# Placing part of the edge sort without loops, result tables kept apart, and node passes over two blocks at a time

### What does this kernel compute?

```python
edge_index = jnp.stack([src, dst])
x = _layernorm(x + attention_by_source(x, edge_index, node_vec, ...))      # L0: 8 heads, leaky relu, exp, segment sums over src
x = _layernorm(x + spect(x, edge_index, edge_weight1, ...))                # L1, below
x = _layernorm(x + transformer(x, edge_index, ...))                        # L2: attention over dst with self loops, norm, gelu FFN, norm
x = _layernorm(x + sage(x, src, dst, ...))                                 # L3, below

def spect(x, ...):                     # twice: conv1, conv2
    conv = segment_sum(edge_attr * x[src], dst) @ w + b
    h = relu(lin(x, fc11) + conv + lin(x, fc12) * lin(x, fc13))

def sage_conv(h, src, dst, Ws, Wn, b): # three times, with relu and a residual between
    summed = segment_sum(h[src], dst)
    deg = segment_sum(ones, dst)
    return h @ Ws.T + (summed / maximum(deg, 1.0)[:, None]) @ Wn.T + b
```

### What was edited?

In the placing half of the sort every engine's 49 blocks are written out instead of a loop of four (or two) blocks. The copies of keys and rows into small tiles (`key_now`, `cargo`) go; the ranking and the scatter read `payload` itself. Ranking moves in between the look-ups. In both halves the reciprocal root of the norm moves from GpSimd (add, power) to a square root on ScalarE and a reciprocal on VectorE, and in the order of VectorE the offset comes after the one-hots. The normalisation and its store come one block later.

The inverse degrees stay in SBUF as one column per tile instead of going to memory; the sage layers no longer load them as broadcast lines. VectorE's product with them (`average`) goes, and ScalarE scales while it copies the edge result, in four pieces of 128 columns.

Conv2 and sage2, whose results nothing gathers, store the dense part into a table `products` and the edge part into a table `by_target`, with rows of 512 bytes that follow each other, in place of `pair`. Layer0 clears `by_target` as a third table. `node_pass` loads both tables, its other operand and its results for two node blocks per DMA (8 rows of 512 bytes per partition); its computation still goes by single blocks, unrolled by 8.

```diff
+def all_blocks(blocks, body, unroll):
+    for b in range(blocks):
         body(b, b % unroll, b // unroll)
...
# sort, VectorE
+                dve.reciprocal(rstd[:, q, :], root[:, q, :]).then_inc(rstd_done, 1)
+                dve.wait_ge(rstd_done, m + 1)
                 dve.scalar_tensor_tensor(offset[:, q, :], mv[:, q, :, 0], -1.0, rstd[:, q, :], ALU.mult, ALU.mult).then_inc(offset_done, 1)
...
             def counting(b, s, turn):
+                two_slots(count)(b, s, turn)
                 beside(find_offset, 1, False)(b, s, turn)
-                two_slots(count)(b, s, turn)
                 beside(statistics, 0, False)(b, s, turn)
...
-                dve.tensor_copy(key_now[w][:, s, :], k.payload[w][:, bass.ds(b * TB, TB), 0]).then_inc(keys_staged[w], 1)
-
-            def rank_block(w, b, s, turn):
...
             def place_block(b, s4, turn4):
                 s, turn = s4 % 2, turn4 * 2 + s4 // 2
-                beside(find_offset, 1, True)(b, s4, turn4)
                 for w in BOTH:
                     prepare(w, b, s, turn)
+                beside(find_offset, 1, True)(b, s4, turn4)
+                beside(statistics, 0, True)(b, s4, turn4)
                 for w in BOTH:
-                    rank_block(w, b, s, turn)
...
                 for j in range(TB):
                     for w in BOTH:
+                        dve.scalar_tensor_tensor(junk2[:, w, j, :], key_row[w][:, s, j * P:(j + 1) * P], k.payload[w][:, b * TB + j, 0:1], k.before[:, :],
+                                                 ALU.is_equal, ALU.mult, accum_out=rank[w][:, s, j:j + 1]).then_inc(ranked[w], 1)
+                    for w in BOTH:
                         dve.wait_ge(looked[w], b * TB + (j + 1))
                         dve.scalar_tensor_tensor(junk[:, w, j, :], look[w][:, j % 2, 0:NCOL], 1.0, oh_col[w][:, s, j, :],
                                                  ALU.mult, ALU.mult, accum_out=found[w][:, s, j:j + 1]).then_inc(found_ok[w], 1)
...
-                    dve.tensor_copy(cargo[w][:, s, :, :], k.payload[w][:, bass.ds(b * TB, TB), :]).then_inc(cargo_ready[w], 1)
-            run_blocks(dve, EDGE_BLOCKS, place_block, 4)
+            all_blocks(EDGE_BLOCKS, place_block, 4)
...
# sort, TensorE, ScalarE, GpSimd
-            run_blocks(pe, EDGE_BLOCKS, place_block)
+            all_blocks(EDGE_BLOCKS, place_block, 2)
...
+            def find_root(m, q, t):
+                act.wait_ge(aggr_done, m * TB + TB)
+                act.activation(root[:, q, :], mv[:, q, :, 1], ACT.Sqrt, bias=k.eps[:, 0:1]).then_inc(root_done, 1)
...
-                    beside(normalise(j), 1, True)(b, s, turn)
-                beside(keep_nv, 0, True)(b, s, turn)
-            run_blocks(act, EDGE_BLOCKS, keep, 4)
+                    if j == 1:
+                        beside(find_root, 0, True)(b, s, turn)
+                        beside(keep_nv, 0, True)(b, s, turn)
+                    beside(normalise(j), 2, True)(b, s, turn)
+            all_blocks(EDGE_BLOCKS, keep, 4)
...
-                pool.tensor_tensor(shifted[:, q, :], mv[:, q, :, 1], k.eps[:, :], ALU.add).then_inc(shift_done, 1)
-                pool.wait_ge(shift_done, m + 1)
-                pool.tensor_tensor(rstd[:, q, :], shifted[:, q, :], k.neg_half[:, :], ALU.pow).then_inc(rstd_done, 1)
...
-                                                in_=cargo[w][:, s, j, :], in_offset=None).then_inc(sent[w][s], 16)
-            run_blocks(pool, EDGE_BLOCKS, placing, 4)
+                                                in_=k.payload[w][:, b * TB + j, :], in_offset=None).then_inc(sent[w][s], 16)
+            all_blocks(EDGE_BLOCKS, send, 2)
...
# layer0
-                for pair in k.pair:
-                    sp.dma_start(pair[bass.ds(b * PART, PART), D:2 * D].rearrange("(p r) c -> p r c", p=P),
+                for rows in (k.pair[0][:, D:2 * D], k.pair[1][:, D:2 * D], k.apart[1]):
+                    sp.dma_start(rows[bass.ds(b * PART, PART), :].rearrange("(p r) c -> p r c", p=P),
...
# layer
-        total = ps("p_total", [P, 2, 512]) if mean else sb("total", [P, 2, BLK])
+        total = sb("total", [P, 2, BLK])
...
-        halves = pair.rearrange("r (h c) -> (r h) c", h=2)
+        ends, at_ends = (pair[1], k.at_end[1]) if apart else (pair.rearrange("r (h c) -> (r h) c", h=2), k.at_pair)
...
-                sp.dma_start(scale[:, s, :], as_row(line[cols]).to_broadcast([P, BLK])).then_inc(lines_in[s], 16)
+                if not mean:
+                    sp.dma_start(scale[:, s, :], as_row(k.weight_dram[1][cols]).to_broadcast([P, BLK])).then_inc(lines_in[s], 16)
...
-                sp.dma_start(block_rows(pair, n)[:, :, 0:D], yo[:, q % 4, :].rearrange("p (j c) -> p j c", j=TB)).then_inc(stored[q % 4], 16)
+                sp.dma_start(block_rows(pair[0], n) if apart else block_rows(pair, n)[:, :, 0:D], yo[:, q % 4, :].rearrange("p (j c) -> p j c", j=TB)).then_inc(stored[q % 4], 16)
...
-                act.copy(y[:, s, :], p_y[:, :]).then_inc(y_ready, 1)
+                if mean:
+                    for j in range(TB):
+                        cols = slice(j * D, (j + 1) * D)
+                        ins = act.activation(y[:, s, cols], p_y[:, cols], ACT.Identity, scale=k.inv[:, bass.ds(b * TB + j, 1)])
+                else:
+                    ins = act.copy(y[:, s, :], p_y[:, :])
+                ins.then_inc(y_ready, 1)
...
-                dve.tensor_tensor(avg[:, s % 2, :], total[:, s % 2, :], scale[:, s, :], ALU.mult).then_inc(avg_done, 1)
...
# node_pass
+        def rows_of(table, m):
+            return table[bass.ds(m * BIG_BLK, BIG_BLK), :].rearrange("(p j) c -> p j c", j=2 * TB)
...
-                sp.dma_start(a[:, s, :].rearrange("p (j c) -> p j c", j=TB), block_rows(a_table, b)).then_inc(a_in[s], 16)
+                for i in range(2):
+                    sp.dma_start(by_row(a[:, q, i, :]), rows_of(pair[i], m)).then_inc(a_in[q], 16)
...
+            def store_u(m, q, turn):
+                sp.wait_ge(u_done, m * 2 + 2)
+                store_pair(m, store, xn[:, q, :], u_stored[q])
...
# build
-        layer(nc, k, "conv2", pair0, True, True, False, k.W["conv2"], ("gated", 2), pair0, None, pair1)
-        node_pass(nc, k, "value", pair1, paired=True, relu_plus=k.x1, store=k.x2, dense=(k.W["Wvo"], col("bo")), target=k.sums)
+        layer(nc, k, "conv2", pair0, True, True, False, k.W["conv2"], ("gated", 2), pair0, None, k.apart)
+        node_pass(nc, k, "value", k.apart, relu_plus=k.x1, store=k.x2, dense=(k.W["Wvo"], col("bo")), target=k.sums)
...
-        layer(nc, k, "sage2", pair1, True, True, True, k.W["Wn2T"], ("linear", k.W["Ws2T"], col("b2_3"), False), pair1, k.x3, pair0)
-        node_pass(nc, k, "last", pair0, paired=True, store=out)
+        layer(nc, k, "sage2", pair1, True, True, True, k.W["Wn2T"], ("linear", k.W["Ws2T"], col("b2_3"), False), pair1, k.x3, k.apart)
+        node_pass(nc, k, "last", k.apart, store=out)
```

More of the change, by code:

```diff
@@ L292, in sort_edges @@
         stats, mv = sb("stats", [P, 4, TB, 6]), sb("mv", [P, 4, TB, 2])
-        shifted, rstd, offset = (sb(n, [P, 4, TB]) for n in ("shifted", "rstd", "offset"))
+        root, rstd, offset = (sb(n, [P, 4, TB]) for n in ("root", "rstd", "offset"))
         total = [ps(f"total{w}", [P, 512]) for w in BOTH]
@@ L304, in sort_edges @@
         rows_in = [[sem(f"rows_in{w}{s}") for s in range(2)] for w in BOTH]
-        keys_staged, ranked, cargo_ready = two("keys_staged"), two("ranked"), two("cargo_ready")
+        ranked, place_ready = two("ranked"), two("place_ready")
         sent = [[sem(f"sent{w}{s}") for s in range(2)] for w in BOTH]
@@ L308, in sort_edges @@
         x_in, stored = ([sem(f"{n}{q}") for q in range(4)] for n in ("x_in", "stored"))
-        stats_done, aggr_done, shift_done, rstd_done, offset_done, xn_done = (
-            sem(n) for n in ("stats_done", "aggr_done", "shift_done", "rstd_done", "offset_done", "xn_done"))
+        stats_done, aggr_done, root_done, rstd_done, offset_done, xn_done = (
+            sem(n) for n in ("stats_done", "aggr_done", "root_done", "rstd_done", "offset_done", "xn_done"))
         block = nc.Block()
@@ L372, in placing @@
                 beside(load_x, 0, True)(b, s, turn)
-                beside(store_x, 2, True)(b, s, turn)
+                beside(store_x, 3, True)(b, s, turn)
             run_blocks(sp, EDGE_BLOCKS, counting, 4)
-            run_blocks(sp, EDGE_BLOCKS, placing, 4)
-            finish_nodes(store_x, 2)
+            all_blocks(EDGE_BLOCKS, placing, 4)
+            finish_nodes(store_x, 3)
             for q in range(4):
@@ L400, in statistics @@
                 if later(m, 4):
-                    dve.wait_ge(xn_done, m - 3)
+                    dve.wait_ge(root_done, m - 3)
+                    dve.wait_ge(offset_done, m - 3)
                 dve.wait_ge(stats_done, m * TB + TB)
@@ L632, in sorted_lists @@
         resets_ready = sem("resets_ready")
```

(120 more changed lines are left out.)

146 lines of the change are left out of this document (65 added, 81 removed).

### Where does the old version spend its time?

The page is one execution under the profiler, slowest core; times in us unless marked ns, Lnnn a source line. Parts: engine busy times, 40 slices in busy tenths (PEclk is TensorE's granted clock), DMA queues, the critical chain, the costliest instruction groups (busy, mean ns, idle before and its releaser), DMA issues. The chain is left out here.

```text
span 6652.7 us, 93973 instructions
## 1 busy us (share of the span) xinstructions
PE 4373.8 (66%) x17989; PEld 2627.6 (39%) x17989; DVE 4452.9 (67%) x13586; ACT 2854.5 (43%) x5929; POOL 4350.1 (65%) x4820
## 2 busy tenths in 40 slices
PE   4566663444468878865588887999956656655530
PEld 1133332333345545533355554444434444433320
DVE  6788885777744456679788886888833345555668
ACT  2244442444434434457533334888822223322237
POOL 1166665777767777743477774666667777777766
PEclk6588886777789999999999998999977778889975
DMA  3333334444467779889633331323257678889989
GB/s 115 129 105 93 93 97 120 140 139 139 115 176 208 203 246 279 276 289 373 237 85 84 86 82 64 104 99 104 93 182 209 203 252 277 276 274 321 327 289 339
DMA packets 900528, 1217.69 MB, mean 183 GB/s; under 512 B 125383, under 2 KB 532122, under 8 KB 900294
## 3 DMA queue, kind: packets, MB, share of 16 engines
q1 hardware_dynamic: 774130, 968.42, 46.2%
q0 software_dynamic: 122304, 245.49, 12.3%
q10 hardware_dynamic: 3910, 1.98, 0.1%
HBM read 789.45 MB, written 426.51 MB: 183 GB/s over the span
## 5 line engine op out<-in xcount | busy, mean ns | idle before, releaser
L1040 POOL DMA_INDIRECT pair<-sage_y,at_pair x588 | 587.9, 1000 | 203.7 <-issue 168.8
L597 POOL DMA_INDIRECT sorted<-sort_cargo,sort_place x392 | 389.2, 993 | 217.1 <-issue 114.1
L1032 POOL DMA_INDIRECT sage_rows<-pair,at_other x392 | 392.4, 1001 | 131.7 <-issue 117.4
L1040 POOL DMA_INDIRECT pair<-conv_y,at_pair x392 | 385.2, 983 | 135.2 <-issue 113.3
L1132 PE MATMUL sage_p_m<-sage_ut,all_w 128*128 128x512 f32 x588 | 372.1, 719 | 152.0 <-DVE sage_ot L1243 148.3
L1161 ACT ACTIVATE sage_ut<-sage_p_t 128x512 f32<-128x512 f32 x294 | 175.9, 598 | 599.2 <-PE sage_p_t L1118 571.3
L1920 PE MATMUL ffn_p_h<-ffn_xt,Wf 128*128 128x512 f32 x784 | 402.6, 596 | 3.0 <-ACT ffn_xt L1950 3.0
L1928 PE MATMUL ffn_p_f<-ffn_hidden,Wf 128*128 128x512 f32 x784 | 399.8, 592 | 0.0
L530 PE MATMUL sort_look<-sort_base,sort_oh_turned 128*128 128x391 f32 x784 | 357.1, 584 | 10.6 <-DVE sort_junk L483 10.6
L1243 DVE TENSOR_SCALAR sage_ot<-sage_p_m,vec 128x512 f32<-128x512 f32 x196 | 146.0, 745 | 318.3 <-PE sage_p_m L1132 317.7
L1957 ACT ACTIVATE ffn_hidden<-ffn_p_h,vec 128x512 f32<-128x512 f32 x392 | 268.8, 686 | 143.2 <-PE ffn_p_h L1920 143.2
(11 more groups left out here) (317 smaller groups left out, 14452.3 us busy)
## 6 DMA issues: line engine op xcount, KB each, us to landing
sage_a<-pair SPq DMA_DIRECT2D x196, 512.0 KB, 7.0
pair<-sage_yo SPq DMA_DIRECT2D x294, 256.0 KB
pair<-layer_zeros SPq DMA_DIRECT2D x98, 512.0 KB
pair<-conv_yo SPq DMA_DIRECT2D x196, 256.0 KB
conv_a<-pair SPq DMA_DIRECT2D x98, 512.0 KB, 5.4
value_a<-pair SPq DMA_DIRECT2D x98, 512.0 KB
last_a<-pair SPq DMA_DIRECT2D x98, 512.0 KB
sage_same<-same SPq DMA_DIRECT2D x147, 256.0 KB
```

The costliest lines, as they stand in the source:

```text
L597: pool.indirect_dma_start(out=k.sorted_dram[w][:, :], out_offset=bass.IndirectOffsetOnAxis(ap=place[w][:, s, j:j + 1], axis=0), in_=cargo[ ...
L1032: pool.indirect_dma_start(out=rows[:, b % 4, j * W:(j + 1) * W], out_offset=None, in_=source[0:NPAD, :], in_offset=bass.IndirectOffsetOnAx ...
L1040: pool.indirect_dma_start(out=halves, out_offset=bass.IndirectOffsetOnAxis(ap=k.at_pair[:, t:t + 1], axis=0), in_=y[:, b % 4, j * D:(j + 1 ...
```

### How fast was the old version?

| what | value |
|---|---|
| median of 3 runs | 6651.19 us (6647.87 to 6654.49) |
| the profiled execution, its own time | 6654.49 us |
| its span in the profile | 6652.7 us |
| mean granted clock of TensorE | 0.851 of full speed |
| busy: TensorE matmul, VectorE, ScalarE, GpSimd | 66%, 67%, 43%, 65% |
| DMA | 1217.69 MB, mean 183 GB/s |
| scatter of the sort (L597, GpSimd) | 392 of 993 ns, 389.2 us; idle before them 217.1 us, of which issue 114.1 |
| copy of the edge result (L1150, ScalarE, sage) | 147 of 586 ns |
| scaled copy of one 128x128 piece (L1724, ScalarE) | 482 ns |

### What was predicted before the run?

Stages were bound one by one: counting by DVE, placing by a DVE, TensorE and ScalarE cycle, layers partly by DMA load. 6651 - 60 - 85 - 12 - 25 - 10 + 8 = 6467 us, between 6405 and 6540.

### Faster or slower?

The edit saved 2.3% of the run time.

The changed kernel took 6497.85 us (median of 4 runs, 6490.19 to 6506.54) against 6649.53 us before: a ratio of 0.9773, with a 95% interval of 0.9756 to 0.979. The profiled execution took 6490.19 us, its span is 6488.4 us, 164 us less than before.

What follows compares the result with a forecast made beforehand.

Steps and rivals of the forecast that it cites:

- Counting: forecast 60 us: In the sort's counting, DVE's 69.9 us wait for GpSimd's rstd goes, one small reciprocal per block comes; 60 us booked.
- Placing: forecast 85 us: In the sort's placing (703 us), writing out, dropped copies and the moved offset shorten the engine cycle; 85 us booked.
- 42.7 us of loop wraps: In placing, writing out the blocks removes the loop wraps, 42.7 us.
- some 40 us of copies and offset: In placing, cargo and key copies (16.4 + 15.3 us) and the offset leave the stretch from last look-up to next one-hots.
- GpSimd's floor: In placing, 392 indirect DMAs of 0.99 us with 114 us of issue between, 503 us; placing was to stay above it.
- Lighter DMA in the layers: forecast 47 us: Gapless stores and no scale lines unload DMA engines: 12 us in conv2, 25 in sage2, 10 in sage1, none in sage0.
- A third set of zeros: In layer0, clearing one more table costs perhaps 2 us.
- The two node passes: forecast 3 us lost in each: In both passes, a larger first load and last store cost about 3 us each.
- 4 KB runs give nothing: In the value pass, DVE is busy 319 of 363 us and waits for data only at the start, so no gain.
- The rival: Sage layers: ScalarE's four pieces delay 147 scatters by 1.3 us, 195 us return, about 6665 us; chance of slower overall 0.03.

### Why the sum came near and which of its steps failed

**Main cause.** The change made the kernel faster (6649.53 to 6497.85 us) because of the sort alone: the kernel before with just the new sort stage took 6489.45 us, ratio 0.9749 (0.9733 to 0.9766), no slower than the full change at 0.9773 (0.9756 to 0.979). In the traces counting fell from 304 to 241 us and placing from 709 to 611 us; all stages behind them together fell by 4 us, which is within what they move from run to run.

**Counting: forecast 60 us, measured 63 us.** The forecast was that VectorE's wait for GpSimd's reciprocal root, 69.9 us in all, goes when the root is taken on ScalarE and the offset is found behind the one-hots. That held. With the offset put back ahead of the one-hots and the root left on ScalarE, counting took 266 us: the order is then worth 25.6 us, and the root's move the other 37 us.

**Placing: forecast 85 us, measured 97 us, but not by the sum that was forecast.** The forecast added two gains, 42.7 us of loop wraps and some 40 us of copies and offset that leave the stretch between two blocks, as if each came off by itself. The runs show that they do not add. Between the first and the last of ScalarE's copies of the running counts (`sort_base`), placing took 680 us before. Written out and with nothing else changed it took 655 us, 25 us less. With the new order and no copies but still in loops it took 685 us, 5 us more. With both it took 580 us, 100 us less. That the forecast size came near is therefore partly luck. One reading was wrong as well: the copies of keys (15.3 us) do not lie between the last look-up and the next one-hots; in the trace each follows the one-hots of its list. That placing would stay above GpSimd's floor held: after the change GpSimd was busy for 399 us of it, with 109 us of issue between its DMAs, together 508 of 611 us.

The traces show two things behind this. First, the wraps: with the new order in loops, VectorE waited 67.7 us at ten wraps instead of 42.7 us, so what the shorter blocks gave was lost there; why a wrap became dearer is open. Second, TensorE's clock: in the kernel that was only written out, the first 100 us ran at a granted clock of 0.91 with blocks of 12.0 to 12.9 us, and the rest at 0.75 with blocks of 13.6 to 13.7 us. A tile of look-ups paced by TensorE took 2.9 us where the clock was down and 2.0 us where it was full. About 40 blocks that are some 1.1 us longer make 45 us; without them, that kernel would be at about 610 us, an estimate from its own early blocks. In the full change the clock of placing was 0.91. That its shorter gap between two blocks keeps the clock up is argued from these traces; no run changes the gap alone.

The forecast also left out the ranking, which moved in between the look-ups: with it put ahead of them again, still written out, placing took 19.3 us longer. The third look-up then waits until VectorE has read the first, 16.2 us in all, a wait that the full change does not have.

**Lighter DMA in the layers: forecast 47 us, measured 8 us at most.** This step failed. It read the excess of conv2 (529 us) and the last sage layer over conv1 (509 us) as DMA load, because the DMA shares were 0.87 and 0.93 against 0.73. The share did fall, to 0.84 in both, but conv2 took only 3 us less, the last two sage layers together 5 us and the first 1 us. Not even that can be credited to the change: in the eight traces conv2 took 525.9 to 529.8 us with the layers of before and 526.2 to 530.6 us with the changed ones, and the last two sage layers 1061.6 to 1066.7 us and 1057.5 to 1063.9 us. GpSimd's groups in conv1 and then conv2 of the changed kernel show the bound (busy, mean ns of one | idle before them):

```profile
L1045 POOL DMA_INDIRECT pair<-conv_y,at_pair x196 | 189.7, 968 | 64.3 <-issue 55.5 <-ACT conv_y L1159 8.6 <-PE conv_p_x L1102 0.3
L1037 POOL DMA_INDIRECT conv_rows<-x,at_other x196 | 187.7, 958 | 69.4 <-issue 58.2 <-POOLq L70 10.0 <-ACT conv_y L1159 1.2
...
L1037 POOL DMA_INDIRECT conv_rows<-pair,at_other x196 | 196.9, 1005 | 66.1 <-issue 57.6 <-POOLq L70 6.7 <-ACT conv_y L1159 1.8
L1045 POOL DMA_INDIRECT by_target<-conv_y,at_end x196 | 194.4, 992 | 69.5 <-issue 57.9 <-ACT conv_y L1159 11.6
```

In conv2, GpSimd's own instructions and the issue between them make 196.9 + 57.6 + 194.4 + 57.9 = 506.8 us of the stage's 526.2 us. The rest of its idle time is 13.4 us of waiting for ScalarE and 6.7 us at the stage's start; none of it is put down to a transfer. Its instructions are longer than in conv1, 1005 against 958 ns for the gathers and 992 against 968 ns for the scatters, and that, with some 3 us more of waiting for ScalarE, makes most of the excess. Why they are longer was not tried. In the last sage layer they became a little shorter as the DMA share fell, 1005 against 1025 ns and 989 against 1004 ns, so load may have some part in it.

A third set of zeros in the first attention layer was booked at 2 us; that layer took 772.3 us before and 771.2 us after, so no run shows this cost.

**The two node passes: forecast 3 us lost in each, measured 4 us in value and 11 us in last.** That 4 KB runs give nothing where VectorE is busy for 319 of 363 us held: value went from 361.3 to 365.5 us with VectorE's busy time unchanged. In last, the tail was mis-sized. The final store has 106 partitions of 4 KB, where before it had 84 of 2 KB, and behind its issue the DMA share stands at 0.12 to 0.13, what two busy engines of sixteen would give, nearly until the end 11.7 us later; before, the end came 3.1 us after the last issue. Cut into stores of 96 and 10 partitions, it was over in 4.2 us and the last pass took 228.3 us instead of 237.5 us. The Trainium skill, page "DMA: Bandwidth & Descriptors", section "Why a DMA increments its semaphore by 16 and not by 1", says that a transfer uses the largest number of engines up to 16 that divides the slowest dimension of both its sides; worked out for 106 that is 2, and the trace agrees with its share of 0.13.

**The rival, that each scatter of the sage layers waits 1.3 us longer for ScalarE's four scaled pieces, did not come about.** A piece took 368 ns, and the four of a block, which overlap, kept ScalarE busy for 1.14 us (167.6 us in 147 blocks) instead of 0.59 us. But GpSimd's wait for ScalarE's result in those layers changed only from 35.8 us (34.3 + 1.5) to 42.4 us (14.5 + 19.4 + 8.2 + 0.3) over all three layers, and the layers became no longer.

**The total.** 6467 us was forecast; the median is 31 us above it. In the profiled execution, which at 6490.19 us was the shortest of the four, the sort gave 15 us more than booked, the layers 39 us less, and the last pass cost 8 us more. The sum came near because the sort's surplus offset a part of what the layers did not give.

### What carries over to other kernels?

Take the gain of writing out a loop and of a new order inside it from one run with both and one with each: here they were worth 100 us together, 25 us and -5 us alone; the order alone kept the wraps, and writing out alone had a granted clock of 0.75 for most of placing, against 0.91 with both. Before booking anything for lighter DMA, add up the issuing engine's own instructions and the issue between them, leaving its waits out; where that sum is nearly the stage, as in 506.8 of conv2's 526.2 us, expect little from fewer bytes. Look at the number of partitions of the last, odd-sized transfer: with 106 of them the DMA share stood at 0.13, and the end came 11.7 us after the issue, at the very end of the kernel, where nothing hides it.

### What did the runs show of the hardware that was not expected?

A store of 106 partitions of 4 KB moved at 49 to 53 GB/s, its DMA share 0.13, and the kernel ended 11.7 us after its issue; the same store cut into 96 and 10 partitions was through in 4.2 us.

A loop's wrap cost VectorE 4.3 us in placing before and 6.8 us with the new order in loops, but only 0.33 us in counting (3.3 us in ten, in the changed kernel). Between two wraps the traces have 397, 447 and 198 rows of VectorE, its sequencer's included. The Trainium skill, page "Runtime: NRT & Kernel Launch", section "Instruction fetch mechanics", says that a taken branch to a target outside the two pages of 256 instructions at hand waits until a DMA has fetched the page. The longer bodies with the dearer wraps fit that rule; no run here changes the length of a body alone, so it stays open as the cause.

One program text can run at two speeds: in the kernel whose placing was only written out, blocks of placing went from 12.0 to 12.9 us to 13.6 or 13.7 us, as its granted clock went from 0.91 to 0.75 and stayed there.
